# Gated attention's layer norms, constants and context gates moved into the stages before it

### Which function is being tuned?

```python
gate_in = jnp.concatenate([q, k, v], axis=-1)
ig = jnp.transpose(gate_in @ igate_w.T + igate_b, (0, 2, 1))
fg = jnp.transpose(gate_in @ fgate_w.T + fgate_b, (0, 2, 1))
log_f_cum = jnp.cumsum(jax.nn.log_sigmoid(fg), axis=-1)
log_fg_mat = log_f_cum[:, :, :, None] - log_f_cum[:, :, None, :]
log_D = jnp.where(ltr, log_fg_mat + ig[:, :, None, :], -jnp.inf)
max_log_D = jnp.max(log_D, axis=-1, keepdims=True)
D = jnp.exp(log_D - max_log_D)
C = (qh @ kh.T) / sqrt(dh) * D            # per head; then normalised, times v, normed per head
```

### What was edited?

Gated attention gets its own norm tiles: statistics, variance, rstd and shift for all 8 batches, and a ring of 6 normalised batches. Statistics of all batches go into causal attention's steps on DVE (two of them behind the last update), the POOL part and POOL's constants too, four normalisations on ACT, and the turn of batch 0 on PE. ACT, DVE and POOL have no loop in causal attention any more (depth is 8), and batches come in order 0 to 7. The context's part of the gate columns is computed between linear and cross attention (pairs 0 to 2 behind linear attention's last steps, pair 3 into the same PSUM bank after cross attention's second projection), and ACT adds the bias and keeps the sum in SBUF, as `ctx_gates`; DVE adds it to x's part.

```diff
+def gate_columns(pe, w, bank, pair, weights, src, first, last):
+
+    for n in range(NC):
+        for k in range(2):
+            for b in (pair, pair + NB // 2):
+                lo = GATE_WINDOW + k * GATE_ROWS - 8 * pair
+                row = k * GATE_ROWS + b // 4 * 32
+                ins = pe.matmul(bank[row:row + 32, 0:S], w.gates[:, weights + n, lo:lo + 32], src[:, n, b * S:(b + 1) * S],
+                                start=first and n == 0, stop=last and n == NC - 1, skip_group_check=True)
+    return ins
...
+        def context_gates(pair):
+            if pair == 0:
+                wait_weights(pe, w, "ga")
+                pe.wait_ge(w.s_ctx, w.parts_added)
+            gate_columns(pe, w, b_state, pair, NC, c.ctxT, pair == 0, pair == NB // 2 - 1)
+
         over_batches(pe, [(0, turn_x), (1, turn_kq_later), (0, project), (1, turn_kq_first), (1, states), (2, turn_o),
                           (1, attend), (2, output)], depth=4,
                      then={(states, NB - 1): [(projected,), (keys, 0)], (turn_o, NB - 2): [(keys, 1)],
                            (attend, NB - 1): [(turn, 0)], (output, NB - 2): [(queries, 0)],
-                           (output, NB - 1): [(turn, 1)]})
+                           (turn_o, NB - 1): [(context_gates, 0)],
+                           (output, NB - 1): [(context_gates, 1), (context_gates, 2), (turn, 1)]})
...
+        def add_gate_parts():
+            wait_weights(dve, w, "ga")
+            for k in range(2):
+                col = GATE_WINDOW + k * GATE_ROWS
+                part = w.gates[:, NC:2 * NC, col:col + 8]
+                dve.tensor_tensor(part, part, w.gates_v[:, :, k, :], ALU.add).then_inc(w.s_ctx, 1)
...
+                     then={(add_y, NB - 3): [(add_gate_parts,)], (take_out, NB - 2): [(turned,), (stats, 0)], (take_state, NB - 1): [(k_rest, 0)],
...
+            if i == 1:
+                pe.wait_ge(w.s_ctx, w.ctx_kept)
...
         project_q(1)
+        gate_columns(pe, w, b_st[1], NB // 2 - 1, NC, c.ctxT, False, True).then_inc(w.s_ctx, 1)
         project_v(0)
...
+        act.wait_ge(w.s_ctx, w.ctx_summed)
+        act.activation(w.ctx_gates[:, :], b_st[1][:, 0:S], ACT.Identity, bias=w.gate_b[:, 0:1]).then_inc(w.s_ctx, 1)
         copy_v(0)
...
+        first_turn = c.ga_lead["tensor"](pe, (s_xnT, NB), (s_feat, NB), (s_vp, NB))
+        over_batches(pe, [(0, turn_x), (2, scores), (0, project), (3, output), (2, numerators)], depth=4,
+                     then={(numerators, NB - 1): [(first_turn,)]})
...
-        over_batches(act, [(0, copy_x), (0, features), (2, copy_n)], depth=4)
-        if c.next_norm is not None:
-            c.next_norm.scalar_ahead(act, x)
+        normalise = c.ga_lead["scalar"](act)
+        over_batches(act, [(0, copy_x), (0, features), (2, copy_n)], depth=NB,
+                     then={(copy_x, NB - 2): [(normalise, 0)], (copy_x, NB - 1): [(normalise, 1)],
+                           (copy_n, NB - 3): [(normalise, 2)], (copy_n, NB - 2): [(normalise, 3)]})
...
+        stats = c.ga_lead["vector"](dve)
+        over_batches(dve, [(0, norm), (3, mask), (1, features), (4, add_y)], depth=NB,
+                     then={(add_y, 1): [(stats, 0)], (add_y, 2): [(stats, 1)], (add_y, 3): [(stats, 2)],
+                           (mask, NB - 2): [(stats, 3)], (mask, NB - 1): [(stats, 4)], (add_y, NB - 2): [(stats, 5)],
+                           (add_y, NB - 1): [(stats, 6), (stats, 7)]})
...
-        over_batches(pool, [(0, norm)], depth=2)
-        norm_ahead(c, pool, x)()
+        begin, shape, finish, rstd = c.ga_lead["gpsimd"](pool, c.last["lf"])
+        over_batches(pool, [(0, norm)], depth=NB,
+                     then={(norm, 2): [(begin,)], (norm, 3): [(shape,)], (norm, 4): [(finish,)], (norm, 5): [(rstd, 0)],
+                           (norm, 6): [(rstd, 1)], (norm, 7): [(rstd, b) for b in range(2, NB)]})
...
-    DT_RING, CT_RING = 4, 8
+    DT_RING, CT_RING, XN_RING = 4, 8, 6
     dt = c.take([P, DT_RING, 3 * P])
     ct = c.take([P, CT_RING, 3 * P])
+    oT = c.take([P, QUADS, S])
+    ln_stats, ln_mv = c.take([P, NB, NT, 6]), c.take([P, NB, NT, 2])
+    ln_var, ln_rstd, ln_shift = [c.take([P, NB, NT]) for _ in range(3)]
+    xn = c.take([P, XN_RING, NT, D])
...
+    def turn(pe, b):
+        pe.wait_ge(s_xn, b + 1)
+        wait(pe, s_xnT, b - 1)
+        turn_over(pe, ident, xn[:, b % XN_RING], b_turn[b % 2], s_xT)
+
+    def lead_tensor(pe, *free):
+        def first_turn():
+            for s, value in free:
+                pe.wait_ge(s, value)
+            turn(pe, 0)
+        return first_turn
+
+    def normalise(act, b):
+        act.wait_ge(s_rstd, b + 1)
+        wait(act, s_xT, b + 1 - XN_RING)
+        for t in range(NT):
+            ins = act.activation(xn[:, b % XN_RING, t, :], x[:, b * NT + t, :], ACT.Identity, bias=ln_shift[:, b, t:t + 1],
+                                 scale=ln_rstd[:, b, t:t + 1])
+        ins.then_inc(s_xn, 1)
+
+    def lead_scalar(act):
+        return lambda b: normalise(act, b)
+
+    def lead_vector(dve):
+        def stats(b):
+            for t in range(NT):
+                dve.bn_stats(ln_stats[:, b, t, :], x[:, b * NT + t, :]).then_inc(s_stats, 1)
+            dve.wait_ge(s_stats, (2 * b + 1) * NT)
+            c.alone(dve)
+            for t in range(NT):
+                dve.bn_aggr(ln_mv[:, b, t, :], ln_stats[:, b, t, :]).then_inc(s_stats, 1)
+            dve.wait_ge(s_stats, (2 * b + 2) * NT)
+            dve.tensor_scalar(ln_var[:, b], ln_mv[:, b, :, 1], LN_EPS, None, ALU.add).then_inc(s_lnvar, 1)
...
+        def rstd(b):
+            pool.wait_ge(s_lnvar, b + 1)
+            scale_and_shift(c, pool, ln_rstd[:, b], ln_shift[:, b], ln_var[:, b], ln_mv[:, b, :, 0], s_pow, b, s_rstd)
...
-        def turn(i):
-            pe.wait_ge(ln.s_xn, i + 1)
-            wait(pe, s_xnT, i - 1)
-            turn_over(pe, ident, ln.xn[:, i % 2], b_turn[i % 2], s_xT)
-
-        def gate_columns(pair, weights, src):
-            for n in range(NC):
-                for k in range(2):
-                    for b in (pair, pair + NB // 2):
-                        lo = WIN + k * G - H * pair
-                        row = k * G + b // 4 * 32
-                        first, last = weights and pair == 0 and n == 0, not weights and pair == NB // 2 - 1 and n == NC - 1
-                        ins = pe.matmul(b_gates[row:row + 32, 0:S], w.gates[:, weights + n, lo:lo + 32],
-                                        src[:, n, b * S:(b + 1) * S], start=bool(first), stop=last, skip_group_check=True)
-            return ins
-
-        for pair in range(NB // 2):
-            turn(2 * pair)
-            turn(2 * pair + 1)
-            wait_once(pe, pair, s_zero, 2)
-            gate_columns(pair, NC, c.ctxT)
-            pe.wait_ge(s_xnT, 2 * pair + 2)
-            ins = gate_columns(pair, 0, xnT)
-        ins.then_inc(s_gates, 1)
-
         def centred_values(b):
...
-        pe.wait_ge(s_sel, 1)
-        pe.wait_ge(c.last["cl"], NB)
-        for b in range(5):
+        PAIR = NB // 2
+        for b in range(1, PAIR):
+            turn(pe, b)
+        for pair in range(PAIR):
+            if pair == PAIR - 1:
+                pe.wait_ge(s_sel, 1)
+                pe.wait_ge(c.last["cl"], NB)
+                centred_values(0)
+            turn(pe, PAIR + pair)
+            pe.wait_ge(s_xnT, PAIR + pair + 1)
+            ins = gate_columns(pe, w, b_gates, pair, 0, xnT, pair == 0, pair == PAIR - 1)
+        ins.then_inc(s_gates, 1)
+
+        for b in range(1, 5):
             centred_values(b)
...
-        for i in range(2):
-            normalise(i, i % 2)
-        for i in range(NB):
-            copy_x(i)
-            if i + 2 < NB:
-                normalise(i + 2, i % 2)
+        copy_x(0)
+        normalise(act, 4)
+        for b in (1, 2):
+            copy_x(b)
+        normalise(act, 5)
+        for b in (3, 4):
+            copy_x(b)
+        normalise(act, 6)
+        copy_x(5)
+        normalise(act, 7)
+        for b in (6, 7):
+            copy_x(b)
...
-        dve.tensor_scalar(iF[0:G, :], b_gates[0:G, 0:S], w.gate_b[0:G, :], None, ALU.add).then_inc(s_gb, 1)
-        dve.tensor_scalar(gb[f_rows, :], b_gates[f_rows, 0:S], w.gate_b[f_rows, :], None, ALU.add).then_inc(s_gb, 1)
+        dve.tensor_tensor(gb[f_rows, :], b_gates[f_rows, 0:S], w.ctx_gates[f_rows, :], ALU.add).then_inc(s_gb, 1)
+        dve.tensor_tensor(iF[0:G, :], b_gates[0:G, 0:S], w.ctx_gates[0:G, :], ALU.add).then_inc(s_gb, 1)
```

More of the change, by code:

```diff
@@ L59, in over_batches @@
                 phase(s - lag, (s - lag) % group)
+                if then:
+                    for step, *args in then.get((phase, s - lag), ()):
+                        step(*args)
     rounds = (n - depth) // group
@@ L429, in setup @@
     w.loaded = {k: (c.sem("w_" + k), 16 * len(v)) for k, v in loads.items()}
+    w.ctx_gates = sb("ctx_gates", [P, S])
+    w.s_ctx = c.sem("context_gates")
+    w.parts_added, w.ctx_summed, w.ctx_kept = 2, 3, 4
```

(110 more changed lines are left out.)

### What did one profiled run look like?

The page is one execution under the profiler, slowest core; times in us unless marked ns, Lnnn a source line. Parts: engine busy times, 40 slices in busy tenths (PEclk is TensorE's granted clock), DMA queues, the critical chain, the costliest instruction groups (busy, mean ns, idle before and its releaser), DMA issues.

```text
span 766.4 us, 16281 instructions
## 1 busy us (share of the span) xinstructions
PE 639.8 (83%) x4865; PEld 503.8 (66%) x4866; DVE 484.1 (63%) x1638; ACT 348.7 (46%) x874; POOL 265.4 (35%) x362
## 2 busy tenths in 40 slices
PE   7798986799999997997879788736479999999960
PEld 5566674577777755666646555536468999999950
DVE  5888874677777754536773478874844555555536
ACT  2444351366666665553236588733004444444420
POOL 4412221223333243312123034461024555555523
PEclk9999997799999999999999999955559999999995
DMA  8600039666665104200000000029701221112218
GB/s 273 137 4 1 0 49 117 84 86 84 83 83 80 14 3 165 111 1 22 21 15 1 1 2 2 1 73 379 250 28 52 63 71 63 60 58 64 61 44 296
DMA packets 49527, 57.52 MB, mean 75 GB/s; under 512 B 10022, under 2 KB 40171, under 8 KB 49338
## 3 DMA queue, kind: packets, MB, share of 16 engines
q1 hardware_dynamic: 43226, 44.37, 25.8%
q0 software_dynamic: 5088, 10.30, 4.6%
q10 hardware_dynamic: 1152, 2.10, 0.7%
HBM read 34.44 MB, written 10.09 MB: 58 GB/s over the span
## 4 chain that ended last, share of the span: by engine, by line
PE 55%; DVE 13%; issue 7%; ACT 3%; DMA 2%; POOL 2%; POOLq 0%; DVEq 0%; SPq 0%; ACTq 0%
PE bank L2366 10%; PE bank L2376 10%; PE bank L1880 3%; PE bank L1485 2%; PE bank L2344 2%; PE bank L357 2%; PE bank L1109 2%; PE bank L1016 2%; PE bank L2321 2%; PE bank L1894 2%; PE bank L1035 2%; PE bank L1003 2%; PE bank L1495 1%; DVE work L2058 1%; PE bank L1088 1%
## 5 line engine op out<-in xcount | busy, mean ns | idle before, releaser
L2423 ACT ACTIVATE work<-bank,early 128x128 f32<-128x128 f32 x180 | 51.3, 368 | 94.9 <-PE bank L2366 94.9
L2366 PE MATMUL bank<-early 128*128 128x128 f32 x720 | 89.5, 279 | 0.0
L2366 PEld LDWEIGHTS bank<-early 128*128 128x128 f32 x720 | 85.7, 195 | 0.1
L2376 PE MATMUL bank<-work 128*128 x360 | 85.1, 380 | 0.7 <-ACT work L2423 0.7
L2593 POOL DMA_INDIRECT results<-work x45 | 50.5, 1122 | 63.5 <-DVE work L2551 63.5
L1198 ACT ACTIVATE work<-bank 128x384 f32<-128x384 f32 x128 | 59.5, 489 | 26.4 <-PE bank L1093 25.6
L2376 PEld LDWEIGHTS bank<-work 128*128 128x128 f32 x360 | 65.1, 191 | 7.8 <-issue 0.9
L2584 POOL DMA_INDIRECT early<-normalised,work x45 | 44.4, 986 | 60.2 <-DVE work L2532 40.0
L1296 DVE CUSTOM_DVE_ANT_0 work<-bank,causal 128x128 f32<-128x128 f32 x128 | 36.5, 285 | 31.0 <-PE bank L1076 29.7
L1298 DVE CUSTOM_DVE_ANT_0 work<-bank,causal 128x256 f32<-128x256 f32 x128 | 53.7, 420 | 0.2 <-issue 0.2
L2538 DVE COPY early<-work 128x1024 f32 x45 | 31.5, 700 | 30.9 <-PE bank L2366 19.3
(11 more groups left out here) (329 smaller groups left out, 1586.8 us busy)
## 6 DMA issues: line engine op xcount, KB each, us to landing
work<-work SPq DMA_DIRECT2D x96, 128.0 KB, 4.8
work<-in_L_ffn_w SPq DMA_DIRECT2D x2, 3584.0 KB, 30.4
work<-in_L_ffn_w SPq DMA_DIRECT2D x1, 5120.0 KB, 17.3
work<-results SPq DMA_DIRECT2D x8, 512.0 KB, 7.2
early<-in_ctx_T SPq DMA_DIRECT2D x2, 1024.0 KB, 11.2
work<-in_L_ffn_w SPq DMA_DIRECT2D x1, 2048.0 KB, 11.9
normalised<-early ACTq DMA_DIRECT2D x8, 256.0 KB, 6.5
out<-x SPq DMA_DIRECT2D x8, 256.0 KB, 2.8
```

Of the source, the lines that this page charges most:

```text
L2366: ins = pe.matmul(b_h[par][:, f * P:(f + 1) * P], b_.w1s[:, par, n, f * P:(f + 1) * P], b_.xsT[:, par, n, :], start=(n == 0), stop=(n == N ...
L2376: ins = pe.matmul(b_o[par][:, 0:D], b_.hT[:, par, f, :], w2[:, bass.ds(e, 1), f, :].rearrange("p a d -> p (a d)"), start=(f == 0), stop=(f ...
L2423: ins = act.activation(b_.hT[:, par, f, :], banks[2 + par][:, f * P:(f + 1) * P], ACT.Gelu, bias=b_.b1T[:, bass.ds(e, 1), f])
```

### How fast was the old version?

| | before |
|---|---|
| median of the runs | 769.28 us |
| the profiled execution: time, span | 768.14 us, 766.4 us |
| mean granted PE clock | 0.916 |
| busy: PE, DVE, ACT, POOL | 639.8, 484.1, 348.7, 265.4 us |
| last update of x in causal attention begins and ends | 396.40, 397.28 us |
| the bank with all gate sums is complete | 415.21 us |
| first scores of gated attention | 428.53 us |

### What did the forecast say?

The prediction took a latency chain, from causal attention's last update to the gate sums (17.9 us), as the bound. Savings of 11.9 us less 3.5 of costs gave 8.4 us, so 760.9 us, range 757.0 to 765.0.

### Did it help?

Change in run time: -0.82%.

The changed kernel takes 762.73 us (median of 4 runs, 761.69 to 763.67), the kernel before 769.12 us beside it (median of 4, 768.31 to 769.55). The ratio is 0.9918, 95% interval 0.9901 to 0.9935: 6.4 us faster. In the profiled executions the span falls from 766.4 to 760.8 us.

A forecast was written before the change was run, and what follows sets the result against it.

The forecast's parts named there:

- statistics and norms done ahead: Gated attention's prologue: six statistics, four normalisations and POOL's constants done before causal attention's last update, shortening the 17.9 us to gate sums.
- one chain behind the last update, 1.3 + 5.8 = 7.1 us in place of 17.9: Gated prologue: only batch 6's statistics (1.3 us) and one chain from statistics to gate columns (5.8) remain; 10.8 us saved.
- the last batch's chain of 6.9 us: Kernel before, 408.31 to 415.21 us: last batch's statistics to complete gate sums, with 1.1 us of context columns inside.
- Cost of the statistics in causal attention, predicted at 2 us: Causal attention's later steps: five statistics of 1.3 us enter, most fit the gaps of DVE and PE; 2 us charged.
- the 1.1 forecast: Causal attention's end: the last update waits behind one statistics, not two, 1.1 us less, raising the saving to 11.9 us.
- the +0.9 forecast: Causal attention's updates: the 2 us charged for added statistics, set against 1.1 us less wait before the last update.
- Context columns in the passage, predicted to leak 0.5 us: Passage to cross attention: four context column sets, 1.1 us each, go where PE stands idle before 118.25 us; 0.5 us leaks.
- Clock in the shortened prologue, predicted to cost 0.5 us: Gated prologue: gate columns took 1.94 us at 399.56 against 1.05 later; a clock dip in the shortened chain costs 0.5.
- its allowances for ACT and the clock: Gated prologue: 0.5 us for ACT's four normalisations and eight copies in order, and 0.5 us for a clock dip.
- The forecast way to a slower kernel: Last six causal steps stretch 1.3 us each (8 us), cross attention loses 4, half-clock chain 2: 771.5 us; chance slower 0.03.

The follow-up runs named there:

- the second profile: The changed kernel, unaltered, run and profiled once more beside the kernel before: 763.55 us beside 767.84 us, ratio 0.9965.

### Why the time came out at 762.7 us, and what of the prediction held

The prediction was 760.9 us, 8.4 us faster; 6.4 us were measured, and 4.3 us by the medians of ten runs on a second chip. What it named as the gain is the gain, but its terms were off by 1 to 4 us each, in both directions.

**Main cause: statistics and norms done ahead, held.** The gate sums come 11.36 us behind causal attention's last update, where they came 18.00 us behind it: 6.64 us, about the whole of the 6.4. All other intervals of the profiled execution together changed by 0.2 us up to DVE's last instruction. With all statistics and what hangs on them (rstd, normalisations, the first turn) put back behind the last update, and the rest of the change kept (batches in order, the ring of six, the context's columns elsewhere), that interval was 25.93 us and the kernel took 774.71 us, beside 769.02 us before the change on that chip. About 5 of the 25.93 us were half clock on PE; without them it is still longer than 18.00 us. Of the 6.64 us about one is the clock, not the chain: with five matmuls whose results nothing reads in PE's gap of 2.7 us, the unchanged kernel's prologue ran at full clock and took 0.98 us less.

**The term that failed: one chain behind the last update, 1.3 + 5.8 = 7.1 us in place of 17.9.** It was mis-sized by over 4 us: the interval is 11.36 us. The prediction followed the last batch alone, from its statistics to its columns, and did not ask in which order PE takes the work of batches 4 to 7. In the changed kernel PE's program has the turn of a batch, the wait for ACT's copy and the columns of its pair, one pair behind the other, 2.35 us each, and a set of centred values before the last turn. So the last batch was normalised at 402.74 us and turned at 406.2. With PE's order changed alone (the next turn ahead of a pair's columns, the centred values behind them) the interval was 8.08 us, 3.28 less.

The remaining 1 us over 7.1 goes with another step. The prediction took the last batch's chain of 6.9 us from the kernel before and subtracted 1.1 us for the set of context columns inside it. But that set lay in the wait for ACT's copies, which ended at 414.03 us:

```profile
412.95 1.08 ACT L1940 ACTIVATE work<-bank 128x512 f32<-128x512 f32 x2 [0.76 <-PE bank L357]
413.28 1.07 PE L1810 MATMUL bank<-early 128*32 128x256 f32 x16
414.16 1.05 PE L1810 MATMUL bank<-work,early 128*32 128x256 f32 x16
```

The columns that needed the copy began at 414.16 us, so without the context's set they could have begun some 0.1 us earlier, not 1.1. With 0.1 in place of 1.1 the prediction's sum is 8.1 us, an estimate from these rows; 8.08 were measured. No run took that set out alone.

**Cost of the statistics in causal attention, predicted at 2 us: 3.5 us over the kernel before.** The last update came 1.02 us sooner behind the one ahead of it (2.63 us in place of 3.65), close to the 1.1 forecast; all updates from first to last took 2.45 us more, against the +0.9 forecast. With the statistics out of these steps, and with them four normalisations on ACT, POOL's rstd and one turn, the updates took 30.09 us, with them 33.96: 3.87 us. Of these, 2.90 us are two statistics, 1.58 and 1.32 us, and the other four cost 0.98 us together. That DVE was busy 14.5 of 20 us did not mean that a statistics of 1.3 us fits in its gaps: each statistics has two waits for its own results in it, and the two that were dear stood ahead of a norm in DVE's program, on which the next batch's turn waits. The four cheap ones had no norm of this stage behind them. That the place made the difference is read from the steps; no run moved one statistics alone.

**Context columns in the passage, predicted to leak 0.5 us: they gained 1.46.** The passage took 9.31 us in place of 10.77. They filled the gap in which PE had stood idle, and what followed ran at full clock: it took 9.31 or 9.32 us in all five profiles with the columns there, and 10.77 to 10.91 us in all three without them. But that gain is not safe. With the columns moved alone the passage was as short, and cross attention's first steps, at half clock for longer, gave all of it back. In the prologue itself their absence was worth 0.3 us, since they lay in waits: with them put back there the changed kernel's interval was 11.68 us.

**Clock in the shortened prologue, predicted to cost 0.5 us: it did not fall.** PE turned batches 0 to 4 between 393.4 and 398.3 us, where it had been idle from 394.9 to 397.5, and the prologue stayed at 1.00 (0.90 before).

**What the prediction had left out.** Between the passage and causal attention 1.83 us were gained, and in gated attention's steps 1.41 us, in code that the change hardly touches or not at all. Both go with clock levels: 0.86 against 0.72 from 128 to 152 us, and 1.00 against 0.79 from 432 to 440 us. Two profiles of the changed kernel agree on both, but the same cross-attention code took 237.1 us there, 238.9 us with PE's order in the later prologue changed, and 240.5 us with the statistics late. So they go with this program, and not with the idea of the change. Against them stand +0.85 us at the start (+0.23 in the second profile), +1.36 us in the experts (+0.63) and +1.2 us in the last stores (+0.5).

That the total came near the forecast is thus partly luck. With its allowances for ACT and the clock the prologue was to give 9.8 us and gave 6.64, and causal attention's steps cost 1.55 us more than forecast: 4.7 us short. The passage gave 2.0 us more than forecast, and the rest, 3.2 us of clock levels against 3.4 us lost, came to nothing; the medians (6.4 us) differ by 0.8 us more than the profiled spans (5.6 us). The forecast way to a slower kernel, 1.3 us in each of the last six steps, did not come: the six statistics cost half of that, because only two were dear.

The Trainium skill says in "TensorE: Matmul & The Clock Gate", section "Part 1: The HAM clock gate", that the monitor's window is free-running, so that the same kernel can show different amounts of slow matmuls. The two profiles of the changed kernel agree with that in two places: from 24 to 30 us the clock is 0.72 in the first and 1.00 in the second, and from 380 to 388 us it is 1.00 in the first and 0.79 in the second, where causal attention's updates took 1.21 us more. In the passage they do not differ at all.

### What carries over to other kernels?

When work is taken out of a serial prologue, follow each engine's program order through what remains, not only the dependencies of the last item: here PE's order (gate columns ahead of the next turn, and a set of centred values ahead of the last one) cost 3.3 us, half of what the whole change had gained. An engine that is 72% busy had no room for work that waits inside itself and stands ahead of something awaited: 1.3 us of it cost 1.3 to 1.6 us there, and 0 to 0.35 us where nothing of that kind stood behind it. Before a piece of work is subtracted from a chain, see whether the chain was waiting for something else meanwhile: 1.1 us of columns were worth 0.1. And work that merely fills PE's idle gap may be worth keeping where it is: look at the granted clock behind the gap before it is moved, and do not count a clock gain until the next stage's clock has been read too.

### What was not expected of the hardware?

Time saved in one stretch was three times lost again in a stretch behind it, at a lower clock. With the gap filled, 0.98 us was gained in the prologue, and 1.01 us lost in the steps behind it; with the context's columns moved alone, 1.45 us were gained in the passage and 1.59 lost in the stretch behind it; with PE's turns ahead, 3.28 us were gained and 2.45 lost in gated attention's steps, which took 64.1 us at full clock and up to 66.6 us with a stretch at half clock in them, for the same instructions. No run shows that the gain brought the loss about.

In the experts' loop POOL's indirect store took 1.01 us at every second tile in the kernel before, and 1.52 us at most of these tiles in the changed kernel, from about the eighth tile on. All five profiles of the changed kernel and those built on it have it (57.6 to 59.1 us for the 45 stores), none of the three that are or are built on the kernel before (50.5 us); the shift of that stage against the kernel before shrinks by 1.0 to 1.5 us meanwhile. The change does not touch this loop. No run here tells why; it stays open.
